# Another order of steps and other ScalarE copies in a two-layer attention block on eight cores

## The chip, the cores and the metric

One Trainium2 chip, all eight cores. Each core computes one of the eight batch elements; nothing passes between cores. The time is that of the slowest core, in microseconds on the device.

## What is computed

The reference, cut to what matters (256 tokens, width 256, 16 heads of 16, four experts of 1024):

```python
x = x + attention0(layernorm(x), ctx, ctx)      # clipped relative positions in logits and in values
x = x + moe_ffn(layernorm(x))                   # argmax router, 4 experts, exact gelu, layer norm
x = x + attention1(layernorm(x), ctx, ctx)      # causal, no relative positions
x = x + bitlinear(layernorm(x))                 # ternary weight, 8-bit activations

logits = einsum('bhqd,bhkd->bhqk', q, k) + einsum('bhqd,qkd->bhqk', q, rel_k)
w = softmax(logits)
x = einsum('bhqk,bhkd->bhqd', w, v) + einsum('bhqk,qkd->bhqd', w, rel_v)
```

## The kernel before

The 256 queries of a core are two tiles of 128. Two layers times two tiles make four passes of attention, and a pass has eight pairs of heads, so 32 pairs in all: pairs 0 to 15 are layer 0, 16 to 31 layer 1. Every engine walks the same list of steps, ORDER, and carries out its own part of each; what an engine does not take part in it skips. ORDER is written out by hand in ORDER_TABLE. Within an engine the instructions run in that order, and between engines semaphores hold them. The DMA queues of SyncE (SP) and GpSimd (POOL) walk it too.

The steps that matter here:

- **scores n**: TensorE (PE) makes the logits of pair n in one of three PSUM banks (two products, L932); VectorE (DVE) adds the relative part or the mask and takes the row minimum (two custom instructions, L702); ScalarE (ACT) takes the exponential twice (L577). PE may be three pairs ahead of DVE, DVE three ahead of ACT.
- **probs_T n**: PE turns the probabilities (four transposes in layer 0, L962) into one of two banks, and then either ACT (L536) or DVE (L712) copies them to SBUF. ON_SCALAR lists the pairs that ACT copies. A bank is filled again only when the copy of two slots before is done.
- **weigh g, unload g**: PE multiplies four pairs by the values (L982), DVE takes the result out (L736, in layer 1 L744). **sums g, inverse g** make and transpose the reciprocals of the row sums.
- **values0, keys1, values1**: projections of the context (L854), copied by DVE (values0, L707) and ACT.
- **unload 1** and **unload 3** on the SP queue: once all pairs of a tile are exponentiated, four DMAs write the probabilities to w_scr in DRAM (L411) and one reads their diagonal band back (L413). **band_T 0** and **band_T 1** wait for that: DVE masks the band (L748), PE transposes it (L999), ACT copies it. **rel_v** multiplies it by the relative values, **out0** by the output weight. Each tile then runs ffn_stats, ffn_in, router and experts, which is a chain of short steps from engine to engine.
- **up** (16 steps, 17 products each, L854), **gelu** (4), **down** (4, L1047), **ffn_out**: the feed-forward part. gelu and exp are different functions of ACT, and between them stands a load of its table.
- **l1_stats, l1_in, l1_q**: norm and queries of layer 1. **out1, x3_stats, quantise, bit, finish**: the tail.

On the POOL queue, four loads of expert weights go out early, four more when the band of tile 0 has landed, and the weights of down and of layer 1 when the band of tile 1 has landed.

Of the kernel before, what the change touches and what calls it, by code (L numbers as in the profile page):

```python
# [87 lines left out]
def wt_slot(n):  # L88

    return n + n // RG  # L90

ON_SCALAR = (0, 3, 4, 9, 10, 12, 15, 16, 17, 18, 21, 22, 23, 24, 25, 28, 29, 30, 31)
SLOTS_ON_SCALAR = {wt_slot(n) for n in ON_SCALAR}


def copies(slot):
# [6 lines left out]


ORDER_TABLE = """
    keys1 0
    scores 0, values0 0
    scores 1  # L110
    scores 2
    scores 3, probs_T 0
    scores 4, probs_T 1
    scores 5
    scores 6
    scores 7, probs_T 2, probs_T 3
    scores 8, sums 0
    scores 9, values1 0
    scores 10, inverse 0, sums 1, probs_T 4
    scores 11, probs_T 5  # L120
    scores 12, weigh 0, unload 0, probs_T 6, probs_T 7
    scores 13, inverse 1, probs_T 8, weigh 1, probs_T 9, band_T 0, unload 1, b1 0
    scores 14
    scores 15, sums 2, rel_v 0, probs_T 10, probs_T 11, out0 0, ffn_stats 0, weigh 2, inverse 2
    probs_T 12, ffn_in 0, sums 3, unload 2, probs_T 13, router 0, probs_T 14, probs_T 15, experts 0
    weigh 3, inverse 3, unload 3, up 0, up 1, band_T 1, up 2, gelu 0, rel_v 1
    up 3, out0 1, up 4, ffn_stats 1, up 5, ffn_in 1, up 6, router 1, up 7
    experts 1, gelu 1, down 0, down 1, up 8, up 9, up 10, gelu 2, ffn_out 0
    l1_stats 0, l1_in 0, up 11, up 12, down 2, up 13, gelu 3, l1_q 0, up 14
    up 15  # L130
    scores 16
    scores 17
    scores 18
    scores 19, down 3, ffn_out 1, probs_T 16, probs_T 17
    scores 20, l1_stats 1, probs_T 18, probs_T 19
    scores 21
    scores 22, weigh 4, l1_in 1, sums 4
    scores 23, inverse 4, probs_T 20, l1_q 1, probs_T 21, probs_T 22, sums 5, probs_T 23, unload 4
    scores 24
    scores 25  # L140
    scores 26
    scores 27, inverse 5, weigh 5, probs_T 24, probs_T 25, unload 5
    scores 28
    scores 29, sums 6
    scores 30, probs_T 26, probs_T 27
    scores 31, out1 0, inverse 6, probs_T 28, unload 6, weigh 6, probs_T 29, probs_T 30, probs_T 31
    sums 7, x3_stats 0, inverse 7, weigh 7, unload 7, quantise 0, out1 1, x3_stats 1, bit 0
    quantise 1, bit 1, finish 0, finish 1
"""
ORDER = [(step, int(n)) for step, n in (entry.split() for entry in ORDER_TABLE.replace("\n", ",").split(",") if entry.strip())]  # L150
# [10 lines left out]
def _program(nc, x, mask, consts, packs, late, rows_in, b1, w1_in, wf_in, out):  # L161
    with ExitStack() as stack:
# [130 lines left out]
        def bank(n):  # L293
            return PS[:, n, :]
# [237 lines left out]
        def _(act):  # L532
# [32 lines left out]
            for step, n in ORDER:  # L565
                if step == "scores":
# [12 lines left out]
                    ins.then_inc(exped, 1)  # L579
                elif step == "probs_T" and n in ON_SCALAR:  # L580
                    act.wait_ge(wt_psum, wt_slot(n) + 1)
# [33 lines left out]
        def _(dve):  # L615
# [70 lines left out]
            for step, n in ORDER:  # L686
# [18 lines left out]
                elif step == "values0":  # L705
                    dve.wait_ge(v0_psum, 1)
                    V.tensor_copy(v0[:, :, :, 0:DK], bank(5).rearrange("p (k h d) -> p k h d", k=T, d=DK)).then_inc(v0_ready, 1)  # L707
                elif step == "probs_T" and n not in ON_SCALAR:
                    dve.wait_ge(wt_psum, wt_slot(n) + 1)
# [461 lines left out]
```

## Time and profile before

| | |
|---|---|
| time, three runs | 140.1 us median, 139.53 to 140.36 |
| profiled execution, slowest core | span 140.9 us |
| fastest core of the profiled execution | 134.8 us |
| PE busy | 125.3 us, 89% of the span |
| DVE, ACT, POOL busy | 81.7, 60.7, 43.2 us |

The profiled execution is the slowest core's; the other cores of the same execution can be read as well, and they differ by six microseconds though they run the same program. A busy PE in these rows is also one whose products stand in the pipeline, so idle time before a row says more than busy time does.

### The profile page before, as it was taken

What the parts mean: (1) busy time and instruction counts of PE and PEld (TensorE: products, weight loads), DVE (VectorE), ACT (ScalarE), POOL (GpSimd) and SP (SyncE); (2) the same over time, 40 slices, a digit from 0 to 9 for tenths busy, and PEclk for the clock granted to TensorE, in tenths of its full rate; (3) what the DMA queues carried; (4) which work ended last, traced back from release to release, by engine and by line L of the source; (5) the groups of instructions that cost most, each with busy time, mean ns of one, the idle gap of its engine ahead of it and who ended that gap; (6) DMA issues with size and microseconds to landing.
All of it is one profiled execution on the core that took longest, in us unless ns stands there. A gap on an engine that the chain in (4) does not pass through costs nothing.

```text
span 140.9 us, 2851 instructions; the slowest of 8 cores (134.8 to 140.9 us)
## 1 busy us (share of the span) xinstructions
PE 125.3 (89%) x1000; PEld 110.0 (78%) x1000; DVE 81.7 (58%) x327; ACT 60.7 (43%) x181; POOL 43.2 (31%) x61
## 2 busy tenths in 40 slices
PE   7987999999995699799999999999999899998621
PEld 7866888898674588679999999999998669885300
DVE  6742916999994266781014354400338698778982
ACT  3134166999995145210610110020029777799000
POOL 8409999993403720142103200300000212000110
PEclk9999999999999689999999999999999999999975
DMA  4898271979934199913394000000000000000002
GB/s 112 164 332 253 62 233 55 154 188 323 331 138 115 17 224 293 357 48 112 50 287 191 0 5 0 0 0 5 0 0 0 0 0 5 2 2 0 5 0 74
DMA packets 7370, 14.57 MB, mean 103 GB/s; under 512 B 1628, under 2 KB 3932, under 8 KB 7356
## 3 DMA queue, kind: packets, MB, share of 16 engines
q0 software_dynamic: 1840, 6.95, 17.8%
q1 hardware_dynamic: 4828, 6.52, 17.1%
q10 hardware_dynamic: 688, 0.92, 1.8%
q8 instruction: 8, 0.13, 0.4%
q14 instruction: 6, 0.05, 0.1%
HBM read 11.24 MB, written 2.87 MB: 100 GB/s over the span
## 4 chain that ended last, share of the span: by engine, by line
PE 48%; DMA 14%; ACT 11%; DVE 10%; issue 8%; POOL 4%; SPq 3%; DVEq 0%; ACTq 0%
PE PS L854 28%; PE PS L932 7%; ACT w L577 6%; PE PS L1047 5%; DMA w_scr<-w 5%; DMA rel<-e_scr 4%; ACT rel L577 3%; PE PS L962 3%; POOL rel L453 3%; DMA band<-w_scr 3%; DMA FN<-in_pack_k 3%; DVE sm L702 2%; PE PS L999 2%; ACT wt L536 1%; PE PS L982 1%
## 5 line engine op out<-in xcount | busy, mean ns | idle before, releaser
L577 ACT ACTIVATE rel<-sm,mx 128x256 f32<-128x256 f32 (+1 forms) x48 | 24.7, 548 | 6.5 <-DVE mx L702 5.5
L438 POOL TENSOR_TENSOR rs<-rs,minus_half 128x1 f32<-128x1 f32 x10 | 5.9, 595 | 64.0 <-DVE rs L630 63.9
L702 DVE CUSTOM_DVE_ANT_0 sm<-PS,rel 128x256 f32<-128x256 f32 x32 | 18.0, 614 | 3.1 <-issue 3.1
L932 PE MATMUL PS<-k,q 128*128 128x256 f32 x64 | 16.5, 398 | 0.0
L854 PE MATMUL PS<-w,w_mem 128*128 128x128 f32 x128 | 15.8, 278 | 0.0
L854 PE MATMUL PS<-rel,w_mem 128*128 128x128 f32 x128 | 15.6, 278 | 0.0
L854 PEld LDWEIGHTS PS<-rel,w_mem 128*128 128x128 f32 x128 | 14.9, 192 | 0.3
L854 PEld LDWEIGHTS PS<-w,w_mem 128*128 128x128 f32 x128 | 14.9, 192 | 0.2
L608 ACT ACTIVATE w<-PS 128x512 f32<-128x512 f32 x4 | 2.4, 597 | 28.4 <-PE PS L854 28.4
L932 PEld LDWEIGHTS PS<-k,q 128*128 128x128 f32 x64 | 12.4, 204 | 1.6
L962 PE MATMUL PS<-const_mem,rel 128*128 128x128 f32 x80 | 12.0, 280 | 1.4 <-ACT wt L536 1.3
L702 DVE CUSTOM_DVE_ANT_0 sm<-PS,mask_add 128x256 f32<-128x256 f32 (+1 forms) x32 | 9.9, 352 | 4.3 <-issue 2.8
L962 PEld LDWEIGHTS PS<-const_mem,rel 128*128 128x128 f32 x80 | 9.3, 162 | 3.7 <-ACT rel L577 1.7
L932 PE MATMUL PS<-k,w 128*128 128x256 f32 (+1 forms) x64 | 11.6, 327 | 0.0
L536 ACT ACTIVATE wt<-PS 128x512 f32<-128x512 f32 (+1 forms) x19 | 9.3, 517 | 4.8 <-PE PS L962 4.8
L577 ACT ACTIVATE w<-sm,mx 128x256 f32<-128x256 f32 x16 | 10.2, 752 | 1.3 <-DVE mx L702 1.3
L932 PEld LDWEIGHTS PS<-k,w 128*128 128x128 f32 x64 | 9.6, 191 | 0.6
L577 ACT ACTIVATION_READ_ACCUMULATOR rel<-sm,mx 128x1 f32 x48 | 9.3, 194 | 0.0
L712 DVE COPY wt<-PS 128x512 f32<-128x512 f32 (+1 forms) x13 | 8.2, 644 | 0.8 <-PE PS L962 0.7
L982 PE MATMUL PS<-wt,v 128*32 128x128 f32 x224 | 7.8, 276 | 0.0
L1047 PE MATMUL PS<-wf_mem,w 128*128 128x256 f32 x32 | 7.4, 379 | 0.0
L807 DVE TENSOR_SCALAR w<-PS,const_mem 128x256 f32<-128x256 f32 x4 | 1.7, 476 | 9.7 <-PE PS L854 9.7
(164 smaller groups left out, 221.1 us busy)
## 6 DMA issues: line engine op xcount, KB each, us to landing
w_mem<-in_w POOLq DMA_DIRECT2D x8, 512.0 KB, 8.9
rel<-e_scr SPq DMA_DIRECT2D x8, 158.0 KB, 3.2
wf_mem<-in_wf POOLq DMA_DIRECT2D x1, 1024.0 KB, 9.6
e_scr<-band ACTq DMA_DIRECT2D x2, 384.0 KB, 4.3
band<-w_scr SPq DMA_DIRECT2D x2, 384.0 KB, 3.6
late_mem<-in_late POOLq DMA_DIRECT2D x1, 768.0 KB, 10.5
w_scr<-w SPq DMA_DIRECT2D x4, 158.0 KB, 5.0
w_scr<-rel SPq DMA_DIRECT2D x4, 158.0 KB, 5.4
```

Source lines behind the costliest of these rows:

```text
L438: Gp.tensor_tensor(rs[:, n:n + 1], rs[:, n:n + 1], minus_half[:, :], ALU.pow).then_inc(rs_ready, 1)
L453: Gp.memset(rel0[:, :, :, :], 0.0).then_inc(zeros_made, 1)
L536: return A.activation(dst, src, ACT.Copy)
L577: ins = A.activation(dst, sm[:, n % S_RING, i, 0:nk], ACT.Exp, bias=mx[:, a, h:h + 1], scale=-1.0, accum_out=sums[:, a, h:h + 1])
L702: ins = V.tensor_tensor_reduce(out=sm[:, n % S_RING, i, 0:nk], in0=bank(n % S_RING)[:, i * S:i * S + nk], in1=added, scale=1.0, scalar=3.0 ...
L712: V.tensor_copy(*copy_of(n)).then_inc(wt_sbuf[0], 1)
L854: ins = TE.matmul(dst, lhsT, rhs, start=i == 0, stop=i == len(pairs) - 1, **kw)
L932: ins = TE.matmul(bank(n % S_RING)[:, i * S:i * S + nk], q, k, start=True, stop=True)
L962: ins = TE.transpose(bank(PT + slot % 2)[:, (i * T + kt) * P:(i * T + kt + 1) * P], src, ident)
L982: ins = TE.matmul(bank(PO)[ROWS * r:ROWS * (r + 1), g * P:(g + 1) * P], v, wt[:, pair % WT_RING, kt, i, :], start=first, stop=last, skip_g ...
L999: ins = TE.transpose(dst, band[:, n, o, R * j:R * (j + 1), :].rearrange("p j h -> p (j h)"), ident)
L1047: ins = TE.matmul(part(DOWN[n // 2], D), gelu_T[:, i, :], wf[:, i, :], start=i == 0, stop=i == IC - 1)
```

## The change

Only two tables change: the order of the steps, and the pairs whose transposed probabilities ACT copies (22 in place of 19). No instruction is added or taken from PE, SP or POOL, and the DMAs keep their order in each queue.

```diff
-ON_SCALAR = (0, 3, 4, 9, 10, 12, 15, 16, 17, 18, 21, 22, 23, 24, 25, 28, 29, 30, 31)
+ON_SCALAR = (1, 2, 4, 6, 9, 10, 11, 12, 13, 14, 15, 16, 17, 18, 19, 21, 22, 26, 28, 29, 30, 31)
 ORDER_TABLE
-    keys1 0
-    scores 0, values0 0
...
-    scores 9, values1 0
...
-    scores 13, inverse 1, probs_T 8, weigh 1, probs_T 9, band_T 0, unload 1, b1 0
-    scores 14
+    values0 0, keys1 0
+    scores 0
...
+    scores 13, values1 0, inverse 1
+    scores 14, weigh 1, unload 1, probs_T 8, probs_T 9, probs_T 10, b1 0, band_T 0
```

Three places matter. The first is PE around band_T 0. In the rows of the order, `x4` with 128x256 is two pairs of scores, `x4` with 128x128 of L962 (before) or L961 (after) is one probs_T, L982 or L981 is weigh, L999 or L998 is band_T. Before:

```order
L932 MATMUL PS<-k,q 128x256 x2
L989 MATMUL PS<-const_mem,inv 128x128
L962 MATMUL PS<-const_mem,rel 128x128 x4
L982 MATMUL PS<-wt,v 32x128 x16
L962 MATMUL PS<-const_mem,rel 128x128 x4
L999 MATMUL PS<-const_mem,band 128x128 x6
L932 MATMUL PS<-k,q 128x256 x4
```

And after:

```order
L931 MATMUL PS<-k,q 128x256 x2
L853 MATMUL PS<-wf_mem 128x256 x4
L988 MATMUL PS<-const_mem,inv 128x128
L931 MATMUL PS<-k,q 128x256 x2
L981 MATMUL PS<-wt,v 32x128 x16
L961 MATMUL PS<-const_mem,rel 128x128 x12
L998 MATMUL PS<-const_mem,band 128x128 x6
L931 MATMUL PS<-k,q 128x256 x2
```

scores 14 and probs_T 10 now stand ahead of band_T 0, and values1 (L853 with wf_mem) has come to just ahead of them.

The second is ACT where gelu (L608, after: L607) meets the exponentials of layer 1 (L577, after: L576). Before:

```order
L608 ACTIVATE w<-PS 128x512 x2
L536 ACTIVATE w<-PS 128x256
L608 ACTIVATE w<-PS 128x512
L577 ACT_TABLE_LOAD
L577 ACTIVATE rel,sums<-sm,mx 128x256 x8
L536 ACTIVATE wt<-PS 128x512 x2
```

And after:

```order
L607 ACTIVATE w<-PS 128x512
L576 ACT_TABLE_LOAD
L576 ACTIVATE rel,sums<-sm,mx 128x256 x4
L607 ACT_TABLE_LOAD
L607 ACTIVATE w<-PS 128x512
L576 ACT_TABLE_LOAD
L576 ACTIVATE rel,sums<-sm,mx 128x256 x4
L535 ACTIVATE wt<-PS 128x512 x2
```

The last gelu has moved behind the exponentials of pairs 16 and 17, with a table load on either side of it: two more loads than before. On PE, scores 16 and 17 moved ahead of down 2 and up 15. The second band of the attention, band_T 1, stands behind three up steps in place of two.

The third is ACT in layer 1's second tile. Before:

```order
L536 ACTIVATE wt<-PS 128x512 x3
L577 ACTIVATE rel,sums<-sm,mx 128x128 x8
L536 ACTIVATE wt<-PS 128x256 x2
L577 ACTIVATE rel,sums<-sm,mx 128x128 x8
L536 ACTIVATE wt<-PS 128x256 x4
```

And after:

```order
L535 ACTIVATE wt<-PS 128x512 x2
L576 ACTIVATE rel,sums<-sm,mx 128x128 x12
L535 ACTIVATE wt<-PS 128x256
L576 ACTIVATE rel,sums<-sm,mx 128x128 x4
L535 ACTIVATE wt<-PS 128x256 x4
```

Two copies of ACT there have gone to DVE, and probs_T 23, which stood ahead of scores 24 on PE, now follows scores 25.

## Rows read from the trace of the kernel before

**Rows 1.** Spans and granted clock of three of the cores

```profile
core 4: 140.7 us, clock 0.970
core 5: 140.9 us, clock 0.970
...
core 7: 139.1 us, clock 0.978
```

**Rows 2.** Core 5 by stretch: length, busy us and count by engine, PEclk, DMA

```profile
80.00:99.80 19.80, 19.80 (x159) 18.95 (x158) 5.50 (x19) 1.47 (x3) 2.00 (x3) 1.00 0.01 2
```

**Rows 3.** Chain that ended last, core 5: start, us, what

```profile
34.55 0.34 SPq L411
...
42.70 3.84 DMA band<-w_scr
```

**Rows 4.** Timeline of PE, core 5: start, us, instruction, [idle before <-releaser]

```profile
47.16 1.50 PE L999 MATMUL PS<-const_mem,band 128*128 128x128 f32 x6 [2.95 <-DVE band L748]
...
62.71 0.23 PE L854 MATMUL PS<-w,b_parts 128*128 128x128 bf16 x1 [0.25 <-DVE w L783]
```

**Rows 5.** Core 5 by microsecond, columns as in rows 2

```profile
49.00:50.00 1.00, 1.00 (x4) 0.81 (x3) 0.00 (x0) 0.57 (x2) 1.00 (x3) 0.50 0.96 127
```

**Rows 6.** Timeline of PE, core 4

```profile
46.47 1.24 PE L999 MATMUL PS<-const_mem,band 128*128 128x128 f32 x6 [2.38 <-DVE band L748]
```

**Rows 7.** Timeline of PE, core 7

```profile
45.39 0.85 PE L999 MATMUL PS<-const_mem,band 128*128 128x128 f32 x6 [1.24 <-DVE band L748]
46.07 1.89 PE L932 MATMUL PS<-k,q 128*128 128x256 f32 x8
47.80 0.61 PE L854 MATMUL PS<-o_ext,mxv 128*128 128x128 f32 x4
...
50.03 1.05 PE L962 MATMUL PS<-const_mem,rel 128*128 128x128 f32 x8
50.92 1.03 PE L854 MATMUL PS<-late_mem,o_T 128*128 128x256 f32 x4
...
59.27 0.23 PE L854 MATMUL PS<-w,b_parts 128*128 128x128 bf16 x1 [0.26 <-DVE w L783]
...
64.85 0.87 PE L999 MATMUL PS<-const_mem,band 128*128 128x128 f32 x6 [1.61 <-DVE band L748]
```

**Rows 8.** Timeline of PE, core 5, ahead of the first scores

```profile
18.43 1.89 PE L854 MATMUL PS<-wf_mem 128*128 128x256 f32 x8
20.16 1.03 PE L932 MATMUL PS<-k,q 128*128 128x256 f32 x4
```

**Rows 9.** Timeline of DVE, core 5, the first scores

```profile
22.47 0.06 DVE L699 MEMSET gate<- 128x1 f32 x1 [4.28 <-DMA rel<-e_scr]
...
23.60 0.68 DVE L707 COPY v<-PS 128x512 f32<-128x512 f32 x1
```

**Rows 10.** Timeline of ACT, core 5, layer 0

```profile
23.71 0.76 ACT L577 ACTIVATE w<-sm,mx 128x256 f32<-128x256 f32 x1 [1.01 <-DVE mx L702]
...
25.40 0.76 ACT L577 ACTIVATE w<-sm,mx 128x256 f32<-128x256 f32 x1 [0.32 <-DVE mx L702]
...
29.05 0.57 ACT L536 ACTIVATE wt<-PS 128x512 f32<-128x512 f32 x1
29.53 0.77 ACT L577 ACTIVATE w<-sm,mx 128x256 f32<-128x256 f32 x1
```

**Rows 11.** Timeline of ACT, core 5, from gelu to layer 1

```profile
104.66 0.60 ACT L608 ACTIVATE w<-PS 128x512 f32<-128x512 f32 x1 [9.56 <-PE PS L854]
105.27 1.28 ACT L577 ACT_TABLE_LOAD   x1
106.56 0.51 ACT L577 ACTIVATE rel<-sm,mx 128x256 f32<-128x256 f32 x1
...
110.34 0.51 ACT L577 ACTIVATE rel<-sm,mx 128x256 f32<-128x256 f32 x1 [0.71 <-PE PS L962]
```

**Rows 12.** Timeline of ACT, core 5, the first exponential of pair 24

```profile
121.96 0.40 ACT L577 ACTIVATE rel<-sm,mx 128x128 f32<-128x128 f32 x1 [0.40 <-DVE mx L702]
```

More of the change, by code:

```diff
@@ L107 @@
 ORDER_TABLE = """
-    keys1 0
-    scores 0, values0 0
+    values0 0, keys1 0
+    scores 0
     scores 1
     scores 2
[L112 to L117, printed above, removed]
-    scores 9, values1 0
-    scores 10, inverse 0, sums 1, probs_T 4
-    scores 11, probs_T 5
-    scores 12, weigh 0, unload 0, probs_T 6, probs_T 7
-    scores 13, inverse 1, probs_T 8, weigh 1, probs_T 9, band_T 0, unload 1, b1 0
-    scores 14
@@ L124 @@
[L124 to L129, printed above, removed]
@@ L130 @@
-    up 15
+    scores 3, probs_T 0, probs_T 1
+    scores 4
+    scores 5, probs_T 2, probs_T 3
+    scores 6, sums 0
+    scores 7
+    scores 8, inverse 0, probs_T 4, weigh 0
+    scores 9
+    scores 10
+    scores 11, probs_T 5
+    scores 12, sums 1, sums 2, probs_T 6, probs_T 7, unload 0
+    scores 13, values1 0, inverse 1
+    scores 14, weigh 1, unload 1, probs_T 8, probs_T 9, probs_T 10, b1 0, band_T 0
+    scores 15, rel_v 0, probs_T 11, out0 0, ffn_stats 0, inverse 2, weigh 2, probs_T 12, probs_T 13
@@ L131 @@
+    unload 2, ffn_in 0, sums 3, router 0, probs_T 14, probs_T 15, experts 0, inverse 3, weigh 3
+    unload 3, up 0, up 1, up 2, band_T 1, up 3, rel_v 1, up 4, gelu 0
+    out0 1, up 5, up 6, ffn_stats 1, ffn_in 1, up 7, gelu 1, router 1, down 0
+    experts 1, down 1, ffn_out 0, up 8, up 9, up 10, l1_stats 0, l1_in 0, up 11
+    l1_q 0, up 12, up 13, up 14, gelu 2
     scores 16
-    scores 17
+    scores 17, down 2, gelu 3, up 15
     scores 18
-    scores 19, down 3, ffn_out 1, probs_T 16, probs_T 17
@@ L135 @@
-    scores 20, l1_stats 1, probs_T 18, probs_T 19
+    scores 19, down 3, probs_T 16, probs_T 17, ffn_out 1
+    scores 20, l1_stats 1, sums 4, probs_T 18, probs_T 19
     scores 21
-    scores 22, weigh 4, l1_in 1, sums 4
-    scores 23, inverse 4, probs_T 20, l1_q 1, probs_T 21, probs_T 22, sums 5, probs_T 23, unload 4
+    scores 22, weigh 4, l1_in 1, inverse 4
+    scores 23, probs_T 20, l1_q 1, sums 5, probs_T 21, unload 4, probs_T 22
     scores 24
-    scores 25
+    scores 25, probs_T 23, inverse 5
@@ L141 @@
     scores 26
[L142 to L147, printed above, removed]
+    scores 27, weigh 5, probs_T 24, probs_T 25
+    scores 28, sums 6
+    scores 29, unload 5, probs_T 26, probs_T 27
+    scores 30
+    scores 31, out1 0, inverse 6, probs_T 28, unload 6, weigh 6, sums 7, x3_stats 0, probs_T 29
@@ L148 @@
+    probs_T 30, probs_T 31, inverse 7, unload 7, weigh 7, quantise 0, out1 1, x3_stats 1, bit 0
     quantise 1, bit 1, finish 0, finish 1
```

## The prediction, made before the changed kernel ran

> **What bounds the kernel now.** I read the spans of the cores first. In one execution the cores differ: cores 4 and 5 end at 140.7 and 140.9 us and core 7 at 139.1 [rows 1]. As all run the same program, what sets the slowest apart from the others is what the time hangs on, so I then read the chain of work that ended last on core 5 and PE's timeline on cores 5, 4 and 7.
>
> The chain says that core 5 waits for a trip through DRAM: the probabilities of tile 0 are written from 34.55 us, that write has landed at 42.70, and the band that is read back 3.84 us later, at 46.54 [rows 3]. PE runs out of work meanwhile: it stands idle for 2.95 us ahead of band_T 0 on core 5, 2.38 us on core 4, and 1.24 us on core 7 [rows 4, 6, 7]. Behind that idle time the granted clock on core 5 is 0.50, the lower of its levels (1.2 GHz), for some microseconds [rows 5]. The price is read from the same path on two cores: from band_T 0 to the first up step is 62.71 - 47.16 = 15.55 us on core 5, and 59.27 - 45.39 = 13.88 us on core 7, which kept its clock [rows 4, 7]. That is 1.67 us lost. Core 7 has a loss of its own, a second wait of 1.61 us ahead of band_T 1 [rows 7].
>
> From there on PE is full: in the stretch from 80 to 99.8 us it is busy for all 19.80 us at full clock [rows 2]. What is saved ahead of it is saved at the end, and a wait of DVE or ACT in it costs nothing. After 105 us ACT and DVE share the path with PE, and in the last sixteen exponentials ACT sets the pace.
>
> **The change, part by part.** The sum is made on core 5 of the profiled execution, 140.9 us.
>
> (a) Up to the write of tile 0. PE now makes values0 and keys1 ahead of scores 0. Four products with their eight records take 20.16 - 18.43 = 1.73 us [rows 8], so scores 0 starts at 20.16 + 1.73 = 21.89 and is there at about 22.9 in place of 21.2. The relative part lands at 22.47 [rows 9], so DVE starts 0.45 us later. Against that, the copy of values0 (0.68 us, standing between pairs 0 and 1 [rows 9]) now runs while DVE waits. DVE does a pair in 1.1 us (22.47 to 23.60 [rows 9]), so pair 1 is done at 22.9 + 2.2 = 25.1. ACT starts pair 0 at 23.71 and pair 1 at 25.40, after a wait of 0.32 [rows 10]. It will start pair 0 at about 24.1 and be free for pair 1 at 25.35. The two edits cancel: **0**. Then ACT goes through pairs 1 to 7 without a pause, and what it copies there is on the path. Before, one copy stands among them, 29.53 - 29.05 = 0.48 us [rows 10]. Now there are two (pairs 1 and 2). So the write starts 0.48 us later, and the band lands later by that or somewhat less: **+0.4 us**.
>
> (b) What fills the wait. scores 14 and probs_T 10 move from behind band_T 0 to ahead of it, into time in which PE stood idle. On core 7, where the clock is full, two pairs of scores take 47.80 - 46.07 = 1.73 us and two probs_T 50.92 - 50.03 = 0.89 us [rows 7], so one of each is 0.87 + 0.44 = 1.31 us off the path after the band. DVE and ACT have room for them in the wait. Some is given back: only one pair of scores now hides ACT's copy of the transposed band ahead of rel_v, and only one probs_T hides DVE's o_T ahead of out0. I take 0.25 us for both: **-1.05 us**. The range is 0 (PE reaches band_T 0 only as much later as it has more work) to -1.31.
>
> (c) The clock. The 2.95 us of idle time shrink. I followed PE through the new order with the durations above: scores 14 and weigh 1 end at 43.6, two probs_T at 44.5. probs_T 10 waits for DVE's copy of pair 8, which stands behind scores 14 and unload 1 on DVE and ends at about 45.1. PE is through at 45.7, and band_T 0 starts at 47.16 + 0.4 = 47.6. This leaves 1.9 us idle on core 5 and about 1.2 on core 4. Core 7 with 1.24 kept its clock, core 4 with 2.38 lost it [rows 6, 7]. 1.9 lies between them, nearer to 2.38, but values1, which ran early before, now fills the stretch just ahead as well. I take it that the clock holds: **-1.67 us**, with 0 as the other end.
>
> (d) The second band. band_T 1 now has a third up step ahead of it, and scores 15 is through earlier, so its write starts earlier. On core 7 two up steps and the wait lie between the first up step and band_T 1, so one is (64.85 - 59.27 - 1.61) / 2 = 1.98 us [rows 7], longer than the wait of 1.61. It hides the wait there; on core 5, which has no such wait, it is **0**. DVE's and ACT's work behind it is covered as before.
>
> (e) Two more table loads. A load is 1.28 us [rows 11]. The last gelu now comes after the exponentials of pairs 16 and 17. In the times of before, scores 16 stands on PE some 3.6 us earlier (up 15 and down 2 have gone behind it), so ACT can start pair 16 at about 102.8, is through with both at 104.7, loads until 106.0, and the last up step ends at 106.2 anyway. gelu is done at 106.9, and the second load at 108.2. Pair 18 then starts at 108.2, which is where it starts now (four exponentials of 0.49 us each after 106.56, 108.55 [rows 11]). Pair 19 starts at 110.34 in both, as it waits for PE's probs_T 16 [rows 11]. Both loads are hidden, with 0.9 us to spare: **0**.
>
> The trace of before shows a switch without a gap: gelu starts at 104.66, the load at 105.27, the first exponential at 106.56 [rows 11], so a switch is 1.28 us. The Trainium skill ("ScalarE: Activation LUTs", What ACT_TABLE_LOAD costs) puts a switch at 1283 ns for the load and about 1380 ns for a drain, 2.66 us together; the load agrees with the row, and the drain has no row here.
>
> (f) The last tile. Two copies less on ACT (pairs 24 and 25 go to DVE, pair 23 too, 26 comes), and scores 24 no longer waits behind probs_T 23. Pair 24's first exponential is at 121.96, after a wait of 0.40 for DVE [rows 12], and the others follow closely. With scores 24 some 0.7 us earlier, the start moves forward by about 0.9, but then DVE has the copies between its own pairs, and pairs 28 to 31 follow DVE at its pace: at the end 0.3 us are left. **-0.3 us**, between -0.9 and +0.3.
>
> The sum: 140.9 + 0.4 - 1.05 - 1.67 - 0.3 = 138.3 us on core 5. Core 4 has the same terms from 140.7 and comes out lower. Core 7: 139.1 + 0.4 - 1.05 - 1.6 - 0.3 = 136.6. So core 5's 138.3 stays the time, 2.6 us less. The profiled execution is 0.8 above the median of the three runs, 140.1; taking that off gives **137.5**, and I say 137.6.
>
> **The rivals.** *The clock still falls.* 1.9 us idle is more than any core had that kept its clock. Then 1.67 comes back: 140.0 in the profiled execution, 139.2 as a median. Against it: PE is busier just before.
>
> *A switch of ACT's table costs twice its row.* Nothing stands between gelu, load and exponential in the rows, but there the load had the engine to itself. If each of the two added switches took 2.57 us, gelu would end at 107.9, the second load at 110.5, and pair 19 would start at 111.5 in place of 110.34: +1.2 us, 138.8. The page named above would have it so.
>
> *The band comes later than its cause (the slow side).* On cores 5 and 7 the write starts at the same time within 0.05 us, and yet PE gets the band at 47.16 and at 45.39 [rows 4, 7]: 1.77 us are decided by what else is on the DMA engines. If the write, 0.48 us later, meets more of POOL's weight loads and the band slips by 1.8 us, the wait is as long as before, the clock falls again, and the sum is 138.3 + 1.8 + 1.67 = 141.8, or 141.0 as a median. It decides from a slip of 1.0 us with the clock lost. Against it: the loads were issued long before, and a later write meets fewer of them.
>
> *The filling doesn't fill.* scores 14, weigh 1 and three probs_T hang on DVE's and ACT's copies. If these chain one behind the other, PE reaches band_T 0 after the band, by about 2 us: the clock holds, but (b) turns from -1.05 to +1.0, and the time is 139.5 or a little more, which is no change.
>
> **How the numbers follow.** A measurement of this kernel can tell about 0.5% from no change, so faster is below 139.4 and slower above 140.8. The forecast (137.6, its own range 136.8 to 138.4) gets 0.60, the fallen clock (139.2) 0.17, the doubled switch (138.8) 0.05, the filling that doesn't fill (139.5) 0.10, the late band (141.0) 0.08. The fallen clock lies near the border and gives 0.05 of its chance to no change. Faster 0.77, same 0.15, slower 0.08. The range goes from 136.8 (the whole of (b) and 0.5 more from (f)) to 139.5, so that most of the filling's case and all of the late band are left out.
>
> **What would show it.** PE's idle time ahead of band_T 0 on the slowest core: about 1.9 us or less, with a granted clock of 1.00 behind it, and band_T 0 to the first up step in some 12.8 us. ACT's eighth exponential pair ends near 35.0. No wait of PE ahead of band_T 1 on any core. Two more table loads between 104 and 108 us, and no wait of PE there. A time near 139.2 with clock 0.50 after the band would make (c) wrong; a PE that comes to band_T 0 with the band long there would make (b) wrong.

## The result, and the profile after

| | before | after |
|---|---|---|
| time, 20 runs each, median | 139.82 us (138.06 to 142.37) | 140.35 us (139.78 to 156.7) |
| ratio of the undisturbed runs | 1 | 1.0069, 95% interval 1.0044 to 1.0094 |
| span of the slowest core, profiled execution | 140.9 us | 138.4 us |
| spans of the other cores | 134.8 to 140.7 us | 136.9 to 138.3 us |
| PE, DVE, ACT busy | 125.3, 81.7, 60.7 us | 124.2, 79.0, 65.7 us |

The changed kernel is 0.7% slower, where I had said 1.8% faster. The ratio leaves out the executions that ended more than 1.5% above the fastest of their kernel, or with one half of the chip slower at a lower clock; for the kernel before some of these are the ones with a late band, which the change mends, and with all of them counted the medians still stand 0.4% apart. The kernel before was run again beside the experiments, in four series, and its medians there are 139.74 to 140.80 us; 140.35 lies among them. So the 0.7% is what the change costs where no core is badly late. Over all executions it changes about nothing, and neither way of counting shows the 1.8% that I had forecast.

Yet the span that the prediction worked out, 138.3 us, is the span that was measured, 138.4; how far that is luck is said further down. The cores of the changed kernel, profiled execution:

```profile
core 0: 137.7 us, clock 0.982
core 1: 138.4 us, clock 0.988
core 2: 137.3 us, clock 0.988
core 3: 138.3 us, clock 0.980
...
core 6: 136.9 us, clock 0.979
core 7: 137.6 us, clock 0.979
```

And four cores of the kernel before that [rows 1] does not show:

```profile
core 0: 137.2 us, clock 0.965
core 1: 134.8 us, clock 0.977
core 2: 135.1 us, clock 0.977
...
core 6: 134.9 us, clock 0.982
```

Against [rows 1] two things have changed. No core is at 140.7 any more, and none is below 136.9, where three cores of before were at 135.1 or less and a fourth at 137.2. The spread is 1.5 us and was 6.1. The good cores have become slower and the bad ones faster.

How a time and a span belong together shows in the runs: each lists the spans of its eight cores, and in all 296 executions of this study, of whatever kernel, the time is 1.75 to 1.93 us above the longest span (median 1.87). The profiled execution of before, span 140.9, was therefore one of about 142.8 us, and not a typical one. Over the 112 executions of before in the four series the slowest core had 138.5 us in the median (137.9 to 139.0 by series), 140.9 or more in only 8 of them, and the median core had 135.9. In the 20 executions of the changed kernel the slowest core had 138.45 and the median core 137.7. The typical core has lost 1.8 us, and the slowest of eight nothing.

**PE at the band of tile 0.** Timeline of PE, changed kernel, core 1 (the slowest):

```profile
38.72 0.60 PE L961 MATMUL PS<-const_mem,w 128*128 128x128 f32 x4
40.00 0.68 PE L961 MATMUL PS<-const_mem,w 128*128 128x128 f32 x4 [0.68 <-ACT rel L576]
40.52 1.03 PE L931 MATMUL PS<-k,q 128*128 128x256 f32 x4
41.38 1.89 PE L853 MATMUL PS<-wf_mem 128*128 128x256 f32 x8
43.11 0.27 PE L988 MATMUL PS<-const_mem,inv 128*128 128x128 f32 x1
43.22 1.03 PE L931 MATMUL PS<-k,q 128*128 128x256 f32 x4
44.18 1.08 PE L981 MATMUL PS<-wt,v 128*32 128x128 f32 x32
45.19 1.16 PE L961 MATMUL PS<-const_mem,rel 128*128 128x128 f32 x8
46.73 0.68 PE L961 MATMUL PS<-const_mem,rel 128*128 128x128 f32 x4 [0.38 <-issue]
47.26 0.82 PE L998 MATMUL PS<-const_mem,band 128*128 128x128 f32 x6
```

The wait of 2.95 us of [rows 4] is gone: band_T 0 (L998) follows its forerunner at once, on all eight cores. PE is not waiting because it is late. From 40.52 it does scores 13, values1 (41.38), inverse 1, scores 14 (43.22), weigh 1 and three probs_T with 0.38 us of idle time among them. The band had been there for some time, as the DMA queue and DVE's mask show (same core, first the SP queue, then POOL's next loads, which wait for the band to land):

```profile
35.52 1.97 SPq L410 DMA_DIRECT2D w_scr<-w  x4
39.77 0.38 SPq L412 DMA_DIRECT2D band<-w_scr  x1
...
43.39 2.96 POOL L458 DMA_DIRECT2D w_mem<-in_w  x4 [3.92 <-DMA band<-w_scr]
```

and DVE:

```profile
44.29 0.63 DVE L701 CUSTOM_DVE_ANT_0 sm<-PS,rel 128x256 f32<-128x256 f32 x1 [0.34 <-issue]
...
45.39 0.42 DVE L735 TENSOR_TENSOR o_ext<-PS,const_mem 128x256 f32<-128x256 f32 x1
45.94 0.69 DVE L711 COPY wt<-PS 128x512 f32<-128x512 f32 x1
46.55 0.43 DVE L747 TENSOR_TENSOR band<-band,const_mem 128x272 f32<-128x272 f32 x1
```

The band had landed by 43.39. The mask (L747) comes 3.2 us later, straight behind a copy, without a wait for the DMA. On a core of the kernel before that was not late it looks like this (core 6, first the SP queue):

```profile
33.26 1.95 SPq L411 DMA_DIRECT2D w_scr<-w  x4
38.45 0.38 SPq L413 DMA_DIRECT2D band<-w_scr  x1
```

and PE:

```profile
41.29 1.08 PE L982 MATMUL PS<-wt,v 128*32 128x128 f32 x32
42.30 0.71 PE L962 MATMUL PS<-const_mem,rel 128*128 128x128 f32 x4
43.00 0.84 PE L999 MATMUL PS<-const_mem,band 128*128 128x128 f32 x6
```

There was no idle time to fill there either: band_T 0 at 43.00 follows probs_T 9. From the write's issue to band_T 0 it is 9.74 us on this core and 11.74 on core 1 of the changed kernel.

**Four stretches.** I cut every core's span at four marks: the start of the second exponential pair (e1), the issue of the write, band_T 0 and band_T 1. In these two kernels the stretches up to band_T 1 repeat from core to core within about 0.1 us where PE does not wait for a band, so they price each edit. Least of the eight cores (profiled execution) in us:

| | e1 to write | write to band_T 0 | band_T 0 to band_T 1 | band_T 1 to end |
|---|---|---|---|---|
| before | 9.14 | 9.74 | 17.69 | 74.14 |
| before, core 5 | 9.15 | 12.61 | 19.35 | 74.39 |
| after | 10.07 | 11.73 | 18.94 | 72.14 |
| after, core 1 | 10.12 | 11.74 | 18.94 | 72.20 |

A core of before without a wait thus becomes 0.93 + 1.99 + 1.25 - 2.00 = 2.2 us longer (the 1.89 us of the third up step move from the last column to the one before it). Core 5 of before becomes 0.97 - 0.87 - 0.41 - 2.19 = 2.5 us shorter. These two cores have e1 at the same time, 25.40. From core to core e1 differs by up to 2.1 us (23.89 to 26.01 in before, 23.77 to 25.40 after), and in the changed kernel that is where its whole spread of 1.5 us comes from.

**The clock.** Core 1 of the changed kernel, columns as in rows 2:

```profile
80.00:99.80 19.80, 19.80 (x159) 18.95 (x159) 7.94 (x26) 2.71 (x4) 1.99 (x3) 1.00 0.00 1
45.00:50.00 5.00, 4.52 (x42) 3.72 (x31) 2.86 (x9) 3.81 (x12) 1.91 (x3) 1.00 0.92 237
```

The granted clock is 1.00 around the band and behind it, where it was 0.50 in [rows 5].

**The table of ACT.** Changed kernel, core 1, ACT:

```profile
102.71 1.28 ACT L607 ACT_TABLE_LOAD   x1
104.29 0.60 ACT L607 ACTIVATE w<-PS 128x512 f32<-128x512 f32 x1 [0.29 <-PE PS L853]
104.90 1.28 ACT L576 ACT_TABLE_LOAD   x1
106.20 0.51 ACT L576 ACTIVATE rel<-sm,mx 128x256 f32<-128x256 f32 x1
...
108.24 0.51 ACT L576 ACTIVATE rel<-sm,mx 128x256 f32<-128x256 f32 x1 [0.95 <-PE PS L961]
```

Both added loads take 1.28 us, as in [rows 11]. gelu still waits for PE, and pair 19 (108.24) still waits for PE's probs_T 16.

### The profile page after: what moved, and what is told of

Same layout as the page of the kernel before. It is cut to its first block, busy times and chain, and to the rows that moved or that the text cites. A ratio compares the mean times of both kernels' runs of the same rounds, so it can differ in the third digit from the quotient of the medians.

```text
span 138.4 us, 2853 instructions; the slowest of 8 cores (136.9 to 138.4 us)
## 1 busy us (share of the span) xinstructions
PE 124.2 (90%) x1000; PEld 108.5 (78%) x1000; DVE 79.0 (57%) x324; ACT 65.7 (47%) x186; POOL 43.2 (31%) x61
## 4 chain that ended last, share of the span: by engine, by line
PE 51%; DVE 12%; ACT 12%; issue 11%; DMA 6%; POOL 4%; SPq 2%; DVEq 0%; ACTq 0%
PE PS L853 30%; ACT rel L576 7%; PE PS L931 6%; PE PS L1046 5%; PE PS L961 5%; DVE sm L701 3%; POOL rel L452 3%; DMA rel<-e_scr 3%; PE PS L981 3%; DMA FN<-in_pack_k 3%; ACT wt L535 2%; ACT w L576 2%; DVE wt L711 1%; PE PS L998 1%; ACT start_mem L535 1%
## 5 line engine op out<-in xcount | busy, mean ns | idle before, releaser
L576 ACT ACTIVATE rel<-sm,mx 128x256 f32<-128x256 f32 (+1 forms) x48 | 24.8, 549 | 13.0 <-DVE mx L701 11.7
L853 PE MATMUL PS<-w,w_mem 128*128 128x128 f32 x128 | 15.7, 278 | 0.0
L853 PE MATMUL PS<-rel,w_mem 128*128 128x128 f32 x128 | 15.6, 278 | 0.0
L931 PE MATMUL PS<-k,q 128*128 128x256 f32 x64 | 15.2, 381 | 0.0
L853 PEld LDWEIGHTS PS<-w,w_mem 128*128 128x128 f32 x128 | 14.9, 192 | 0.2
L853 PEld LDWEIGHTS PS<-rel,w_mem 128*128 128x128 f32 x128 | 14.9, 192 | 0.2
L535 ACT ACTIVATE wt<-PS 128x512 f32<-128x512 f32 (+1 forms) x22 | 11.1, 536 | 4.5 <-PE PS L961 4.4
L961 PE MATMUL PS<-const_mem,rel 128*128 128x128 f32 x80 | 12.0, 282 | 1.3 <-ACT wt L535 1.0
L931 PEld LDWEIGHTS PS<-k,q 128*128 128x128 f32 x64 | 11.6, 190 | 1.5 <-issue 0.2
L931 PE MATMUL PS<-k,w 128*128 128x256 f32 (+1 forms) x64 | 12.1, 329 | 0.1
L961 PEld LDWEIGHTS PS<-const_mem,rel 128*128 128x128 f32 x80 | 9.4, 162 | 3.3 <-ACT rel L576 1.7
L576 ACT ACTIVATE w<-sm,mx 128x256 f32<-128x256 f32 x16 | 10.3, 755 | 1.6 <-DVE mx L701 1.6
L576 ACT ACTIVATION_READ_ACCUMULATOR rel<-sm,mx 128x1 f32 x48 | 9.3, 194 | 0.0
L535 ACT ACTIVATE rel<-PS 128x256 f32<-128x256 f32 (+1 forms) x3 | 1.3, 453 | 16.3 <-PE PS L998 8.2
L981 PE MATMUL PS<-wt,v 128*32 128x128 f32 x224 | 7.8, 276 | 0.5 <-issue 0.5
L981 PEld LDWEIGHTS PS<-wt,v 128*32 128x32 f32 x224 | 5.7, 109 | 2.2 <-issue 1.5
L458 POOL DMA_DIRECT2D w_mem<-in_w x8 | 6.1, 761 | 3.9 <-DMA band<-w_scr 3.9
## 6 DMA issues: line engine op xcount, KB each, us to landing
late_mem<-in_late POOLq DMA_DIRECT2D x1, 768.0 KB, 10.6
```

The costliest lines, as they stand in the source:

```text
L458: pool.dma_start(w1[:, e, :, at], w1_in[e][:, at].rearrange("(c p) i -> p c i", p=P)).then_inc(w1_loaded[half], 16)
L535: return A.activation(dst, src, ACT.Copy)
L576: ins = A.activation(dst, sm[:, n % S_RING, i, 0:nk], ACT.Exp, bias=mx[:, a, h:h + 1], scale=-1.0, accum_out=sums[:, a, h:h + 1])
L853: ins = TE.matmul(dst, lhsT, rhs, start=i == 0, stop=i == len(pairs) - 1, **kw)
L931: ins = TE.matmul(bank(n % S_RING)[:, i * S:i * S + nk], q, k, start=True, stop=True)
L961: ins = TE.transpose(bank(PT + slot % 2)[:, (i * T + kt) * P:(i * T + kt + 1) * P], src, ident)
```

## The experiments

Each median stands beside that of the kernel before, run with it on the same chip; then comes the ratio of the two, formed as above, with its 95% interval. In runs 7, 9, 11 and 13 the ratio is above 1 while the median of all executions is below that of before; there nothing is concluded from the ratio, and the stretches decide. The theory I went in with was A: the new order up to unload 3 (the head) loses, because it puts more of PE's and DVE's work ahead of band_T 0 than most cores have idle time, and the new order behind it gains. The rival B: the head gains, by the clock and the wait, and the middle or the end loses, by the third up step, the table loads or the last tile.

**1 and 2. The head alone, and the rest alone.** The first kernel has the new order and copies up to unload 3 (pairs 0 to 15) and those of before behind it:

```diff
+    values0 0, keys1 0
+    scores 0
...
+    scores 14, weigh 1, unload 1, probs_T 8, probs_T 9, probs_T 10, b1 0, band_T 0
...
```

The second has it the other way round:

```diff
...
-    weigh 3, inverse 3, unload 3, up 0, up 1, band_T 1, up 2, gelu 0, rel_v 1
+    unload 3, up 0, up 1, up 2, band_T 1, up 3, rel_v 1, up 4, gelu 0
...
```

> The new order and the new list of copies up to unload 3 (layer 0's attention, pairs 0 to 15), the old ones behind it. Theory A (the loss is in the head: on every core PE comes to band_T 0 about 3 us later, as its work ahead of it hangs on copies of DVE and ACT, and only 1.3 us of that comes back): 0.5 to 1.5 us slower than before, ratio 1.004 to 1.011, PE without a wait ahead of band_T 0. Theory B (the head gains and the rest loses, by two more table loads and by copies given to DVE): 1 to 2 us faster, ratio 0.985 to 0.993.

> The old order and copies up to unload 3, the new ones behind it. Theory A: the third up step ahead of band_T 1 and the last tile gain a little, 0.3 to 1 us faster, ratio 0.993 to 0.998; no wait of PE for the two added table loads. Theory B: 1 to 3 us slower, ratio 1.007 to 1.02, with a wait of PE or DVE for ACT between the last up step and pair 20.

head_new: 141.05 us beside 139.74, 1.0104 (1.0046 to 1.0163). rest_new: 139.24 us beside 139.74, 0.9909 (0.9865 to 0.9953), more than either theory gave it. B falls. The head costs about 1%, and the rest brings about 1% behind the old head. Behind the new head it brings nothing: from band_T 0 to the end it is 17.05 + 73.91 = 90.96 us in head_new and 18.94 + 72.27 = 91.21 in the changed kernel (medians of the cores). The rest's gain is a wait that it hides, at band_T 1: in before that wait is 1.46 us on core 3 and 1.61 on core 7, and in head_new it is gone but for 0.33 us on one core. On a core of before without it the new middle is worth only 17.69 + 74.24 - 19.58 - 72.18 = 0.2 us (medians of mid_new, run 5). rest_new is the first version that beats both kernels.

**3. The end alone**: the order behind l1_in 1 and the copies of pairs 20 to 31 as in the changed kernel.

```diff
...
-    scores 23, inverse 4, probs_T 20, l1_q 1, probs_T 21, probs_T 22, sums 5, probs_T 23, unload 4
+    scores 23, probs_T 20, l1_q 1, sums 5, probs_T 21, unload 4, probs_T 22
     scores 24
-    scores 25
+    scores 25, probs_T 23, inverse 5
...
```

> Only the last part is new: the steps behind l1_in 1 and the copies of pairs 20 to 31. Theory A: as the prediction's term (f), 0.3 us faster (ratio 0.996 to 1.0). Theory B: DVE with its three more copies paces the last pairs, 0.3 to 1 us slower (1.002 to 1.007).

140.99 us beside 139.74, 1.0003 (0.9955 to 1.0052). Band_T 1 to the end is 74.77 us in the median of the cores and was 74.24, so the new last tile loses 0.5 us by itself. With the new middle ahead of it (rest_new 72.25, against 72.18 in mid_new, which has the old end) it costs 0.1. My step (f) had a gain of 0.3.

**4. Only the filling.** scores 14, unload 1 and probs_T 10 ahead of band_T 0, all else as before.

```diff
-    scores 13, inverse 1, probs_T 8, weigh 1, probs_T 9, band_T 0, unload 1, b1 0
-    scores 14
-    scores 15, sums 2, rel_v 0, probs_T 10, probs_T 11, out0 0, ffn_stats 0, weigh 2, inverse 2
+    scores 13, inverse 1, probs_T 8, weigh 1, probs_T 9
+    scores 14, unload 1, probs_T 10, b1 0, band_T 0
+    scores 15, sums 2, rel_v 0, probs_T 11, out0 0, ffn_stats 0, weigh 2, inverse 2
```

> The kernel before with scores 14, unload 1 and probs_T 10 moved ahead of band_T 0, and nothing else. It asks what filling the wait is worth by itself. Theory A: on cores where the band comes late 1.3 us are saved, on cores where it is there in time about nothing is lost, so 0 to 1 us faster (ratio 0.993 to 1.0). Rival: the slowest core of a usual execution doesn't wait for the band at all, then the same within 0.3 us (0.998 to 1.002).

140.62 us beside 139.74, 1.0075 (1.0033 to 1.0116). This is the prediction's step (b) in pure form, and it loses, which neither expectation had. Core 1, DVE:

```profile
43.86 0.60 DVE L701 CUSTOM_DVE_ANT_0 sm<-PS,rel 128x256 f32<-128x256 f32 x1 [1.43 <-issue]
...
44.92 0.41 DVE L735 TENSOR_TENSOR o_ext<-PS,const_mem 128x256 f32<-128x256 f32 x1
45.26 0.43 DVE L747 TENSOR_TENSOR band<-band,const_mem 128x272 f32<-128x272 f32 x1
```

and PE:

```profile
42.78 1.03 PE L931 MATMUL PS<-k,q 128*128 128x256 f32 x4
43.65 0.60 PE L961 MATMUL PS<-const_mem,rel 128*128 128x128 f32 x4
45.83 0.84 PE L998 MATMUL PS<-const_mem,band 128*128 128x128 f32 x6 [1.58 <-DVE band L747]
```

DVE stands idle for 1.43 us until PE's scores 14 are through (43.81), and its mask of the band stands behind that. PE then waits 1.58 us for the mask, though the band had landed by 42.01 (the start of POOL's next loads on this core): filling a wait on PE has moved DVE's part of the awaited work behind a round trip between the two. Write to band_T 0 is 12.50 us at the least in place of 9.74, and only 0.61 comes back behind it (17.08 for 17.69).

**5. The middle alone**: from unload 3 to l1_in 1 the new order, with ACT's copy of pair 19 as in the changed kernel; ahead of it and behind it all is as before.

```diff
...
-    weigh 3, inverse 3, unload 3, up 0, up 1, band_T 1, up 2, gelu 0, rel_v 1
-    up 3, out0 1, up 4, ffn_stats 1, up 5, ffn_in 1, up 6, router 1, up 7
+    unload 3, up 0, up 1, up 2, band_T 1, up 3, rel_v 1, up 4, gelu 0
+    out0 1, up 5, up 6, ffn_stats 1, ffn_in 1, up 7, gelu 1, router 1, down 0
...
```

> The order of before up to unload 3 and behind l1_in 1, the new order between them: band_T 1 behind three up steps, scores 16 and 17 ahead of the last up step, two more table loads. If the gain of the new rest (0.991 of before) comes from this stretch, 0.985 to 0.993 of before, some 138.5 us. If it comes from the last tile's copies and order, 1.00. If the two added table loads cost what they last, 2.6 us, 1.015 or more.

139.29 us beside 140.80 of before, 0.9898 (0.9785 to 1.0011). The interval is wide, but the cores say the same: band_T 0 to band_T 1 is 19.58 on seven of them, also on one that came to band_T 0 2.4 us late; the rest is 72.18 us. The median core over all runs has 135.4 us in place of 135.9, the slowest of an execution 137.4 in place of 138.9.

**6. values1 back behind scores 9** (in the changed kernel).

```diff
-    scores 9
+    scores 9, values1 0
-    scores 13, values1 0, inverse 1
+    scores 13, inverse 1
```

> The changed kernel with values1 back behind scores 9. Theory that the late values1 (four products and its wait, just ahead of scores 14) holds up the chain to band_T 0: the write's issue to band_T 0 falls from 11.7 us by 1 to 1.9 us, and the time by as much, to about 0.993 of the changed kernel (0.997 to 1.000 of before). Theory that scores 14 with its round trip through DVE does it alone: the work is only shifted to before the write, nothing or less than 0.3 us gained, 1.005 of before.

141.65 us beside 140.80, 1.0137 (1.0058 to 1.0215). Both expectations fall: write to band_T 0 did not shrink, it grew from 11.74 to 13.11. PE, core 1:

```profile
43.41 0.30 PE L987 MATMUL PS<-const_mem,inv 128*128 128x128 f32 x1 [1.42 <-ACT wt L534]
```

inverse 1 waits 1.42 us for a copy of ACT. In the changed kernel that copy stands at 42.25 for 0.58 us, and values1, from 41.38 to 43.11, covers most of the time up to its end. And values1 behind scores 9 holds up scores 10, as DVE's row for pair 10 shows (same core):

```profile
37.45 0.62 DVE L700 CUSTOM_DVE_ANT_0 sm<-PS,rel 128x256 f32<-128x256 f32 x1 [1.44 <-issue]
```

So the late values1 is not idle ballast in the new order: it runs in a wait that is there anyway. Which of the other edits of the head brings that wait along was not tried.

**7. The old beginning** (in the changed kernel).

```diff
-    values0 0, keys1 0
-    scores 0
+    keys1 0
+    scores 0, values0 0
```

> The changed kernel with the beginning of before (keys1, scores 0, then values0). My step (a) said that the new beginning costs nothing: then 1.005 to 1.009 of before, as the changed kernel. Rival: the new beginning delays the first exponential of pair 0 by 0.45 us and that stays: 0.3 to 0.5 us less than the changed kernel, about 1.003.

140.33 us beside 140.80, 1.0101 (1.0057 to 1.0145), the median core at 137.6 as in the changed kernel (137.7). Step (a)'s "the two edits cancel" holds.

**8. The copies of before in layer 0** (with the changed order).

```diff
-ON_SCALAR = (1, 2, 4, 6, 9, 10, 11, 12, 13, 14, 15, 16, ...)
+ON_SCALAR = (0, 3, 4, 9, 10, 12, 15, 16, ...)
```

> The changed kernel's order with the ScalarE copies of before in layer 0 (pairs 0, 3, 4, 9, 10, 12, 15 in place of 1, 2, 4, 6 and 9 to 15). Theory that the order makes the loss: 1.005 to 1.009 of before still, since DVE, on which the band's mask waits, gets the copies of pairs 11, 13 and 14 back. Rival that the copies on ACT among pairs 1 to 7 delay the write and so everything: about 0.5 us less than the changed kernel, 1.003.

144.16 us beside 140.80, 1.0328 (1.0242 to 1.0414), 3.8 us above the changed kernel's 140.35. The rival falls with the wrong sign, and I had the other one too small. e1 to write is 10.51, no earlier; band_T 0 to band_T 1 grows from 18.94 to between 20.44 and 22.81, and the mean clock of single cores falls to 0.955. Order and list of copies are one thing: by the stretch that grows most, the new order needs ACT's copies behind the write (pairs 11, 13 and 14, which were not tried alone with it).

**9. Only the third up step** ahead of band_T 1.

```diff
-    weigh 3, inverse 3, unload 3, up 0, up 1, band_T 1, up 2, gelu 0, rel_v 1
+    weigh 3, inverse 3, unload 3, up 0, up 1, up 2, band_T 1, gelu 0, rel_v 1
```

> The kernel before with one edit: band_T 1 stands behind up 2. Step (d) of the prediction: no wait of PE ahead of band_T 1 on any core, where the kernel before has one on the late cores. If this is where the new middle gains: 0.990 to 0.994 of before, and a mean core about 0.4 us shorter. If the gain comes from the table switch's place or from the shorter chain between the feed-forward steps, 0.998 to 1.002.

139.89 us beside 140.38, 1.0059 (1.0011 to 1.0106), outside both expectations. No core waits at band_T 1, as step (d) says, but a core without that wait gets longer. Core 1, PE:

```profile
62.86 0.82 PE L998 MATMUL PS<-const_mem,band 128*128 128x128 f32 x6
64.64 0.71 PE L853 MATMUL PS<-XN,mxv 128*128 128x128 f32 x4 [0.96 <-ACT rel L535]
```

Behind band_T 1 nothing is left that covers ACT's copy of the transposed band, and rel_v 1 waits 0.96 us. The changed kernel puts up 3 there. From band_T 0 to band_T 1 such a core takes 1.89 us more (19.58 for 17.69) and behind it only 0.71 less (73.53 for 74.24), so it is 1.2 us longer.

**10. Only the table loads.**

```diff
-    l1_stats 0, l1_in 0, up 11, up 12, down 2, up 13, gelu 3, l1_q 0, up 14
-    up 15
-    scores 16
-    scores 17
+    l1_stats 0, l1_in 0, up 11, up 12, up 13, l1_q 0, up 14
+    scores 16
+    scores 17, down 2, gelu 3, up 15
```

> The kernel before with one edit: scores 16 and scores 17 ahead of down 2, the last gelu and up 15, which adds two table loads. Step (e): both loads are hidden, 0.998 to 1.002 of before; PE has no wait for the gelu. Rival, a switch costs twice its row: 1.2 us more, 1.009. Rival, scores 16 and 17 early keep ACT and DVE busy sooner and something is gained: 0.995.

139.44 us beside 140.38, 0.9996 (0.9951 to 1.0040). Band_T 1 to the end is 73.89 us against 74.24: the two loads are hidden, and 0.35 us is gained.

**11. scores 14 and probs_T 10 back behind band_T 0** (in the changed kernel).

```diff
-    scores 14, weigh 1, unload 1, probs_T 8, probs_T 9, probs_T 10, b1 0, band_T 0
-    scores 15, rel_v 0, probs_T 11, out0 0, ffn_stats 0, inverse 2, weigh 2, probs_T 12, probs_T 13
+    weigh 1, unload 1, probs_T 8, probs_T 9, b1 0, band_T 0
+    scores 14
+    scores 15, rel_v 0, probs_T 10, probs_T 11, out0 0, ffn_stats 0, inverse 2, weigh 2, probs_T 12, probs_T 13
```

> The changed kernel with scores 14 and probs_T 10 put back behind band_T 0. If these two alone make PE late at the band: the write's issue to band_T 0 falls from 11.7 us to 10.0 to 10.8, and the time falls by 0.3 to 1 us, 0.996 of the changed kernel (1.000 to 1.004 of before). If it is the place of values1 and the copies: the chain to band_T 0 shortens by the 1.3 us of work but the same work follows it, 1.005 to 1.009 of before.

140.05 us beside 140.38, 1.0035 (0.9992 to 1.0079). Write to band_T 0 is 10.75 (1.0 us less), band_T 0 to band_T 1 is 19.59 (0.64 more). The filling therefore costs 1.0 ahead of the band and returns 0.64 behind it: 0.35 us lost on every core whose band is not late.

**12. The new middle with three more copies on ACT.**

```diff
-ON_SCALAR = (0, 3, 4, 9, 10, 12, 15, 16, ...)
+ON_SCALAR = (0, 3, 4, 9, 10, 11, 12, 13, 14, 15, 16, ...)
```

> A candidate for a version that beats both: the old head, the new middle, the old end (0.990 of before) and, from the changed kernel's list, ScalarE's copies of pairs 11, 13 and 14, which stand behind the write. With the changed kernel's order, taking these copies (and those of pairs 1, 2 and 6) from ScalarE cost 3.8 us. If they help with the old head too, by what VectorE is relieved of behind the band: 0.980 to 0.986 of before. If the old head has no need of them, 0.988 to 0.992.

139.45 us beside 140.38, 0.9957 (0.9905 to 1.0009). No stretch without a wait for a band differs from mid_new's by over 0.1 us. The old head has no use for them.

**13. values1 behind scores 13** (in the kernel before).

```diff
-    scores 9, values1 0
+    scores 9
-    scores 13, inverse 1, probs_T 8, weigh 1, probs_T 9, band_T 0, unload 1, b1 0
+    scores 13, values1 0, inverse 1, probs_T 8, weigh 1, probs_T 9, band_T 0, unload 1, b1 0
```

> The kernel before with one edit: values1 stands behind scores 13, as in the changed kernel, scores 14 and probs_T 10 stay behind band_T 0. If values1's own 1.73 us of PE is what makes the head late beside the 1.0 us of scores 14: write to band_T 0 grows from 9.74 to 10.5 to 11.5 us on the undisturbed cores, and they end 0.8 to 1.7 us later; the late cores, which wait there, lose less; 1.002 to 1.008 of before. If it only fills waits: 9.75 and 1.000.

139.78 us beside 140.48, 1.0018 (0.9977 to 1.0059). Write to band_T 0 is 10.96 on the median core, 1.2 us more, and band_T 0 to band_T 1 stays at 17.65 at the least. Most of the late values1 is not hidden. In the ratio it hardly shows, as the late cores, which decide, lose little by it.

**14. Copies of pairs 1 and 2 off ACT** (in the changed kernel).

```diff
-ON_SCALAR = (1, 2, 4, 6, 9, ...)
+ON_SCALAR = (4, 6, 9, ...)
```

> The changed kernel with ScalarE's copies of pairs 1 and 2 given to DVE. If the two copies on ACT make the write late: second pair to the write 9.15 us or less in place of 10.09. If DVE's earlier reciprocals and the copies together make DVE the pace there: 9.8 to 10.5. The end follows by the same amount only if PE is not full between the write and band_T 0; it waits 0.7 us for ACT at one place there, so I expect the end to move by most of it.

141.07 us beside 140.48, 1.0127 (1.0075 to 1.0178). e1 to write is 10.60, longer than with the copies on ACT (10.09), and write to band_T 0 is up to 12.14. The write hangs on both engines. In the changed kernel ACT's pairs 3 to 7 look like this (core 1):

```profile
29.05 0.57 ACT L535 ACTIVATE wt<-PS 128x512 f32<-128x512 f32 x1
29.67 0.77 ACT L576 ACTIVATE w<-sm,mx 128x256 f32<-128x256 f32 x1
...
32.10 0.57 ACT L535 ACTIVATE wt<-PS 128x512 f32<-128x512 f32 x1
32.58 0.78 ACT L576 ACTIVATE w<-sm,mx 128x256 f32<-128x256 f32 x1
33.18 0.77 ACT L576 ACTIVATE w<-sm,mx 128x256 f32<-128x256 f32 x1
34.11 0.77 ACT L576 ACTIVATE w<-sm,mx 128x256 f32<-128x256 f32 x1 [0.15 <-DVE mx L701]
```

An exponential follows the one before it in 0.60 us (33.18 - 32.58) and a copy in 0.48 (32.58 - 32.10). The second copy is 0.48 more than before had; pair 7 starts 0.93 behind the last of pair 6, 0.33 more than 0.60; and pair 4 starts 0.62 behind its copy, 0.14 more. That adds up to 0.95, and 0.94 is measured: half of it is the copy I had counted. For pair 7 the row shows that ACT waited for DVE; for pair 4 no row gives the reason of the 0.14.

**15. A copy less on ACT ahead of the write**, in mid_new.

```diff
-ON_SCALAR = (0, 3, 4, 9, ...)
+ON_SCALAR = (3, 4, 9, ...)
```

> The version with the old head, new middle and old end (0.990 of before), and the copy of pair 0, which stands between two exponentials of ACT ahead of the write, given to DVE. If ACT alone sets the pace there: second exponential pair to the write 8.7 us in place of 9.15, and 0.3 to 0.45 us off every core, 0.987. If DVE is as close behind, its added 0.6 us copy delays the pairs that follow by as much and nothing is gained: 9.1 to 9.3 us, 0.990.

138.47 us beside 140.48 of before, 0.9939 (0.9894 to 0.9985). e1 to write is 9.44, 0.3 longer: it did not fall to 8.7, so ACT alone does not set the pace, and the second expectation (9.1 to 9.3) is the nearer one. The median core has 135.7 us, and only 3% of the cores are above 137.5.

**16. The new middle without the added table loads.**

```diff
-    l1_q 0, up 12, up 13, up 14, gelu 2
-    scores 16
-    scores 17, down 2, gelu 3, up 15
+    l1_q 0, up 12, up 13, up 14, gelu 2, down 2, up 15, gelu 3
+    scores 16
+    scores 17
```

> The version with the new middle (0.990 of before) but with the last gelu, down 2 and up 15 ahead of scores 16, so without the two added table loads. If the gain behind band_T 1 is from the order of the feed-forward and norm steps, band_T 1 to the end is 72.4 to 72.6 us, with the table part's 0.3 us lost, 0.992 of before. If it is from the place of scores 16 and 17, 73.5 us and 1.000.

138.43 us beside 140.48, 0.9927 (0.9878 to 0.9976), band_T 1 to the end 72.19 us. The gain is there without the added loads, so it is that of the order of up, rel_v, out0 and the norm steps, which hides the wait at band_T 1; here the place of scores 16 is worth nothing.

Which version is the fastest of rest_new, mid_new, mid_no0 and mid_notab can't be told from their intervals. All four have the old head and the new middle, and three of them are shown to be faster than before, by the medians of all executions too (139.24 for 139.74, 138.47 and 138.43 for 140.48).

## Why the prediction was wrong

**The step that failed is the last one of the sum**, "the profiled execution is 0.8 above the median of the three runs, 140.1; taking that off gives 137.5". A span lies inside the time that is measured, so a span of 140.9 can't belong to an execution of 140.1: the profiled one was the worse one, by the runs about 142.8 us. With 1.87 us added to 138.3 the forecast would have been 140.2; 140.35 was measured. This error alone is 0.8 + 1.87 = 2.7 us.

**Behind it stands the choice of the core.** I took the sum's terms from core 5 because it ended last there. A longest span of 140.9 us or more occurs in 8 of 112 executions; in half of them it is 138.5 or less, so there is less to mend. The profile showed four cores at 137.2 or less, whose waits ahead of band_T 0 are 0.46 us at most, and the sum was not made on any of them.

By its own steps:

- (a) The later write, +0.4: measured +0.94 from e1 to the issue. The beginning is worth 0, as said. The copy I had counted is 0.48 of it; what was missed is mainly that DVE, with a reciprocal and copies of its own, is late for pair 7 (run 14 gives it the copies too, and the write comes later still). The trip itself got shorter: on the eight cores write to read back is 4.1 to 5.5 us in the changed kernel and 5.2 to 8.2 before, so the last band read starts at 40.24 and did at 42.70.
- (b) The filling, -1.05, between 0 and -1.31: mis-sized, and of the wrong sign on most cores. Behind the band 0.64 comes back (runs 1, 4 and 11), ahead of it 1.0 is paid in the changed kernel and 2.8 in band14. It is a gain only on a core whose wait is longer than what it costs ahead.
- (c) The clock, -1.67: right in kind, since no core of the changed kernel falls to 0.50 behind the band. It is worth that only on a core that had lost it. Nor does the length of the wait alone say which core loses it, as the step took it: behind a wait of 2.38 us (before, core 4) and one of 2.03 (mid_notab, core 2) the granted clock was 0.50, behind 2.39 (mid_cop, core 7) and 2.58 (mid_new, core 2) it stayed at 1.00. And the way there was wrong: I had PE through at 45.7 and waiting 1.9 us. weigh 1 ended at 45.19 in place of 43.6, and there was no wait. values1 (1.2 us by run 13) and the later write are in that difference.
- (d) The third up step, 0: right, no wait at band_T 1 on any core. "ACT's work behind it is covered as before" holds because up 3 was moved there too; without it 0.96 us is lost (run 9).
- (e) Two table loads, 0: right, and if anything -0.35 (run 10). By the Trainium skill ("ScalarE: Activation LUTs", What ACT_TABLE_LOAD costs) a switch would be 2.66 us, for the load and a drain together. In the rows of the changed kernel gelu starts at 104.29, the load at 104.90 and the exponential at 106.20, which leaves no room for a drain of that size. The measured row decides, and the rival of a switch that costs twice its row falls.
- (f) The last tile, -0.3: measured +0.1 with the new middle and +0.5 without.

Compared like with like, core 5 of before with core 1 of after, the steps add up: the prediction has +0.4 up to band_T 0, -2.7 behind it and -0.3 at the end, and measured are +0.1, -2.4 and -0.2 (19.35 - 18.94 + 1.98 = 2.4; 74.39 - 72.20 - 1.98 = 0.2). That core is 2.5 us faster. It is only not the core that the time usually hangs on. That the first of the three comes out is luck: the sum had the band arrive 0.4 us later with PE waiting for it, and in fact it was there by 43.39, where it had been 46.54, and PE and DVE were the late ones. For core 7, with a wait of 1.24 us, the same terms gave 136.6, and no core of the changed kernel is below 136.9: the nearer a core is to having no wait, the further off they are.

Of the rivals, *the filling doesn't fill* is what happened: PE reaches band_T 0 after the band, and the clock holds. Its time, 139.5, is no proof of it: it carries the same wrong step of 0.8, and its span of 138.3 + 2.05 = 140.35 us is 2 us too long, as it counts PE's lateness from a band that comes as late as before. The band did not come later than its cause, and the clock did not fall.

## What to carry to other kernels

Before a sum is made on one profiled execution, ask how its span stands to the time of the runs: a span longer than the median time belongs to a bad execution, and what is mended in it is missing in most. Make the sum on the least disturbed core as well, since what fills a wait on one core costs time on every core that does not wait (here 0.35 us in the changed kernel and 2.1 in band14). And where work is moved ahead of an awaited step, look at what the other engines have to do for that step: DVE's mask was the first part of band_T 0, and it moved behind a round trip.

## What the runs showed of the hardware

- The time is 1.87 us above the longest span of the cores (1.75 to 1.93 in 296 executions of 18 kernels).
- Cores with the same program differ in one execution by up to 6 us in before. Of the 6.0 us between cores 5 and 6, 1.3 are there at e1, 2.9 come between write and band_T 0, where core 5 waits for the trip through DRAM, and 1.7 behind it, where its clock is low for some microseconds. From the write's issue to the read's issue it is 5.2 to 8.2 us on the eight cores.
- The later the write was issued behind e1, the faster the trip was, by the medians. In the ten kernels with e1 to write at 9.15 us the median of write issue to read issue is 5.3 to 6.4 us, in the one at 9.44 it is 5.3, in the five at 10.1 to 10.4 (the changed kernel, head_new, val9, s14_back, first) 4.3 to 5.2, and at 10.5 and 10.6 (copies, cop_late) 4.2. That fewer of the weight loads were still under way then is my reading; it was not tried by itself.
- From band_T 0 to band_T 1 the changed kernel takes 18.94 or 18.95 us on each of its eight cores, so edits of 0.3 us there can be priced from one profile, where the ratio of whole runs has an interval of about 0.5% either way. This is not so everywhere: in third_up, with no wait at band_T 1 on any core, the same stretch is 19.57 to 20.14, and from band_T 1 to the end the changed kernel takes 72.14 to 72.36.
- The granted clock fell to 0.50 behind waits of PE of 2.03, 2.38 and 2.95 us and stayed at 1.00 behind others of 2.39 and 2.58.
